# A four-layer decoder on eight cores: sums of the first experts moved to DVE, ternary weights into the pauses of attention, the gate convolution ahead of the output weights

## The edit

- Layer 0's attention: two more matmuls on zeros in the first warming block; the gate's convolution and the product for the context's variance stand ahead of `out_pe` on PE, each behind two matmuls on zeros; the context's first product stands behind the third projection instead of before it. The start of the inner convolution (scale and bias) goes from DVE to ACT.
- Layer 0's experts: all sums are DVE's. The two for expert e-1 stand between the two gate products of expert e.
- Ternary weights: POOL's nine steps are cut into six pieces, one behind each of the first six calls of `l1a_max_parts_pool`.

```diff
-WARM_START = 8
+WARM_START = 10
+        def early_clock_pe(pe):
+            zeros = expd[1][:, 0:P].bitcast(BF16)
+            pe.wait_ge(sig("filled"), 6)
+            for _ in range(2):
+                nc.tensor.matmul(bank[4].rearrange("p (n c) -> p n c", n=4), zeros[:, 0:P], zeros[:, 0:P].unsqueeze(1).broadcast_to([P, 4, P]),
+                                 start=True, stop=True)
         def l0a_pe(pe):
-            for i, j in enumerate(L0A_ORDER):
-                if i == 2:
-                    ctx_norm_pe(pe)
+            for j in L0A_ORDER:
                 nc.tensor.matmul(bank[j], w("l0a_in", P * j, P * j + P), x_all, start=True, stop=True).then_inc(sig("l0a_projected"), 1)
+            ctx_norm_pe(pe)
+            early_clock_pe(pe)
+            ctx_norm_pe_var(pe)
+            early_clock_pe(pe)
+            l0a_gate_pe(pe)
+        def l0a_inner_act(act):
+            act.wait_ge(sig("l0a_convolved"), 5)
+            nc.scalar.activation(a_inner, a_kv[:, 3:3 + T], ACT.Identity, scale=vec("l0a_iw3"), bias=vec("l0a_ib"))\
+                .then_inc(sig("l0a_biased"), 1)
         def l0a_dve(dve):
-            chain(dve, "dve", nc.vector.tensor_tensor(a_kv[:, 3:3 + T], a_conv(1), a_conv(2), ALU.mult))
-            chain(dve, "dve", nc.vector.tensor_scalar(a_inner, a_kv[:, 3:3 + T], vec("l0a_iw3"), vec("l0a_ib"), ALU.mult, ALU.add))
+            nc.vector.tensor_tensor(a_kv[:, 3:3 + T], a_conv(1), a_conv(2), ALU.mult).then_inc(sig("l0a_convolved"), 1)
             ctx_normed_dve(dve)
+            dve.wait_ge(sig("l0a_convolved"), 5)
+            dve.wait_ge(sig("l0a_biased"), 6)
...
         def l0f_dve(dve):
-            for e in range(2, E0 - 2):
+            for e in range(2, E0 - 1):
+                l0f_gate_dve(dve, e, 0)
                 for j in range(2):
-                    l0f_gate_dve(dve, e, j)
+                    l0f_add(dve, nc.vector, e - 1, j)
+                l0f_gate_dve(dve, e, 1)
                 l0f_weight_dve(dve, e)
                 if e == 4:
                     l1f_weights_dve(dve)
-            for j in range(2):
-                l0f_add(dve, nc.vector, E0 - 3, j)
-                l0f_gate_dve(dve, E0 - 2, j)
-            l0f_weight_dve(dve, E0 - 2)
         def l0f_pool(pool):
...
-            for e in range(1, E0 - 3):
-                for j in range(2):
-                    l0f_add(pool, nc.gpsimd, e, j)
         def l1a_pool(pool):
-            l1f_weights_pool(pool)
+            pool.wait_ge(sig("l1f_scales"), 1)
...
                     l1a_max_parts_pool(pool, step // 3 - 1)
+                    if step // 3 - 1 < 6:
+                        l1f_weights_pool(pool, (step // 3 - 1) // 2, (step // 3 - 1) % 2)
-        def l1f_weights_pool(pool):
-            pool.wait_ge(sig("l1f_scales"), 1)
-            for m in range(3):
+        def l1f_weights_pool(pool, m, half):
+            if half == 0:
                 chain(pool, "pool", nc.gpsimd.tensor_scalar(w_whole[:, :], w(L1F_W[m]), w_scale[:, m:m + 1], ROUND, ALU.mult, ALU.add))
                 chain(pool, "pool", nc.gpsimd.tensor_scalar(w_whole[:, :], w_whole[:, :], ROUND, 1.0, ALU.subtract, ALU.min))
+            else:
                 nc.gpsimd.tensor_scalar(tern[m][:, :], w_whole[:, :], -1.0, None, ALU.max).then_inc(sig("l1f_tern"), 1)
         def _(pe):
             l0a_pe(pe)
             out_pe(pe, 0)
-            ctx_norm_pe_var(pe)
-            l0a_gate_pe(pe)
             ctx_keys_pe(pe)
         def _(act):
             ctx_norm_act_rstd(act)
+            l0a_inner_act(act)
             out_act(act, 0)
```

More of the change, by code:

```diff
@@ L383, in l0a_pe @@
             loaded(pe, "l0a_in")
-            for i, j in enumerate(L0A_ORDER):
-                if i == 2:
-                    ctx_norm_pe(pe)
+            for j in L0A_ORDER:
                 nc.tensor.matmul(bank[j], w("l0a_in", P * j, P * j + P), x_all, start=True, stop=True).then_inc(sig("l0a_projected"), 1)
+            ctx_norm_pe(pe)
[3 more added lines that the diff above has]
+            l0a_gate_pe(pe)
         def l0a_out_pe(pe):
-            pe.wait_ge(sig("l0a_convolved"), 5)
+            pe.wait_ge(sig("l0a_convolved"), 6)
             for st in batch:
@@ L1128, in l0f_add @@
             if e >= 2:
-                eng.wait_ge(sig("l0f_summed"), 2 * (E0 - 4) if e == E0 - 3 else 2 * (e - 2) + j + 1)
+                eng.wait_ge(sig("l0f_summed"), 2 * (e - 2) + j + 1)
             issuer.tensor_tensor(l0f_sum[:, j, :], l0f_sum[:, j, :], gated[e % 2][:, j, :], ALU.add).then_inc(sig("l0f_summed"), 1)
```

## The program it belongs to

```python
# layer 0, attention: a gated convolution
u = x @ W_in + b_in                       # three parts of 128 channels
u = short_causal_conv(u, short_w, short_b)  # 3 taps, each channel by itself
gate, k, v = split(u)
y = (causal_conv(k * v, inner_w, inner_b) * gate) @ W_out + b_out   # 4 taps

# layer 0, feed-forward: 8 experts, the 2 best of each token
comb = renormalised_top2(softmax(x @ Wg.T))          # tokens x 8
h = sum(comb[:, e] * (value_e(x) * sigmoid(gate_e(x))) for e in range(8))
y = h @ Wo + bo * comb.sum()

# layer 1, feed-forward: weights rounded to -1, 0, 1
scale = 1 / max(mean(abs(w)), 1e-5)
w_t = clip(round(w * scale), -1, 1)
```

## Where the time went without the edit

| | |
|---|---|
| time, median of 3 runs | 314.79 us (314.61 to 314.79) |
| the profiled execution: its time, its span | 314.05 us, 312.3 us |
| spans of the eight cores | 309.6 to 312.3 us |
| PE busy | 282.3 us (90%) |
| DVE busy | 174.1 us (56%) |
| ACT busy | 153.3 us (49%) |
| POOL busy | 64.7 us (21%) |
| share of PE in the chain that ended last | 65% |
| share of DVE in it | 15% |

### One profiled run, no edit

One profiled execution on the slowest core, in us unless ns is written; L12 is line 12 of the kernel. 1 busy time (PEld: TensorE's weight loads), 2 busy tenths in 40 slices (PEclk: granted clock), 3 DMA queues, 4 the chain that ended last, 5 costly groups with the idle time before them and its releaser, 6 DMA issues.

```text
span 312.3 us, 4616 instructions; the slowest of 8 cores (309.6 to 312.3 us)
## 1 busy us (share of the span) xinstructions
PE 282.3 (90%) x1716; PEld 169.7 (54%) x1716; DVE 174.1 (56%) x370; ACT 153.3 (49%) x292; POOL 64.7 (21%) x112
## 2 busy tenths in 40 slices
PE   7797999999999889999988899988987899898987
PEld 2456987755556333343335489733453565455784
DVE  0555655267997577977842587248342217532552
ACT  1524654357544574655653365437742555423422
POOL 2600056942889602221300000000000000000000
PEclk9879999999999999999999999999999999999999
DMA  6998000000000014000000660000000000000000
GB/s 159 304 346 288 2 2 2 1 0 2 0 0 1 0 43 136 11 1 2 2 0 0 206 225 0 2 0 0 2 1 0 2 0 0 3 0 2 0 0 11
DMA packets 3222, 13.71 MB, mean 44 GB/s; under 512 B 768, under 2 KB 1280, under 8 KB 2816
## 3 DMA queue, kind: packets, MB, share of 16 engines
q1 hardware_dynamic: 3200, 13.42, 13.6%
HBM read 12.96 MB, written 0.46 MB: 43 GB/s over the span
## 4 chain that ended last, share of the span: by engine, by line
PE 65%; DVE 15%; ACT 11%; issue 4%; DMA 3%; SPq 1%; POOL 0%; DVEq 0%; ACTq 0%
PE psum L1041 9%; PE psum L850 5%; PE psum L218 4%; PE psum L786 4%; PE psum L1601 3%; DMA w_sb<-in_weights 3%; PE psum L230 3%; PE psum L799 3%; ACT squares L243 2%; PE psum L1548 2%; PE psum L2344 2%; PE psum L1564 2%; PE psum L1570 2%; PE psum L829 2%; PE psum L1553 2%
## 5 line engine op out<-in xcount | busy, mean ns | idle before, releaser
L218 PE MATMUL psum<-ident 128*128 128x512 bf16 x195 | 53.0, 380 | 0.5 <-DVE wide_out L1639 0.5
L1680 DVE TENSOR_REDUCE negmax<-psum 128x2 f32<-128x1024 f32 (+3 forms) x32 | 25.4, 821 | 6.9 <-PE psum L1553 6.7
L1041 PE MATMUL psum<-x_pad,w_sb 128*128 128x512 f32 x64 | 29.3, 595 | 0.0
L218 PEld LDWEIGHTS psum<-ident 128*128 128x128 bf16 x195 | 18.7, 99 | 16.9 <-issue 2.2
L896 DVE TENSOR_REDUCE smax<-psum 128x4 f32<-128x308 f32 x28 | 13.2, 473 | 14.3 <-PE psum L786 14.3
L850 PE MATMUL psum<-vals,probT 128*128 128x27 f32 (+7 forms) x148 | 20.4, 276 | 0.0
L786 PE MATMUL psum<-kheads,qT 128*128 128x308 f32 (+1 forms) x72 | 19.1, 384 | 0.4
L850 PEld LDWEIGHTS psum<-vals,probT 128*128 128x128 f32 (+1 forms) x148 | 18.4, 191 | 1.9 <-issue 1.8
L868 ACT ACTIVATE probT<-psum 128x640 f32<-128x640 f32 (+1 forms) x18 | 10.9, 608 | 14.5 <-PE psum L799 14.4
L874 ACT ACTIVATE expd<-soft 128x616 f32<-128x616 f32 (+1 forms) x18 | 10.8, 602 | 13.4 <-DVE soft L899 13.4
L1041 PEld LDWEIGHTS psum<-x_pad,w_sb 128*128 128x128 f32 x64 | 11.4, 190 | 10.5 <-issue 9.3
(11 more groups left out here) (397 smaller groups left out, 571.1 us busy)
## 6 DMA issues: line engine op xcount, KB each, us to landing
w_sb<-in_weights SPq DMA_DIRECT2D x1, 3264.0 KB, 13.2
w_sb<-in_weights SPq DMA_DIRECT2D x1, 2048.0 KB, 17.1
w_sb<-in_weights SPq DMA_DIRECT2D x1, 1104.0 KB, 20.1
w_sb<-in_weights SPq DMA_DIRECT2D x1, 896.0 KB, 9.6
w_sb<-in_weights SPq DMA_DIRECT2D x1, 832.0 KB, 21.7
w_sb<-in_weights SPq DMA_DIRECT2D x1, 720.0 KB, 22.8
w_sb<-in_weights SPq DMA_DIRECT2D x1, 704.0 KB, 11.0
ints_sb<-in_ints SPq DMA_DIRECT2D x1, 512.0 KB, 11.4
```

Of the source, the lines that this page charges most:

```text
L218: nc.tensor.matmul(bank[b].rearrange("p (n c) -> p n c", n=4), ident16[:, :], ident16[:, :].unsqueeze(1).broadcast_to([P, 4, P]), start=Tr ...
L1041: nc.tensor.matmul(bank[n], w("l0f_w1", 512 * e + P * blk, 512 * e + P * blk + P), x_all, start=True, stop=True)\
L1680: ins = nc.vector.tensor_reduce(negmax2[n % 2][:, i, :], round_banks("max", step)[:, :, at:at + l1a_len(i)], X, ALU.max, negate=True)
```

## A guess before measuring

The prediction took the kernel as bound by PE nearly everywhere. From 314.8 us, minus 3.3 in layer 0's attention, plus 0.5 in the experts and 0.4 in layer 1's attention, it came to 312.4 us, range 310.6 to 315.1.

## Measured

The edit saved 0.59% of the run time.

The changed kernel takes 312.51 us (median of 8 runs, 311.86 to 315.62), the kernel before 314.70 us in the same comparison (8 runs). The ratio is 0.9941, with a 95% interval of 0.9915 to 0.9966: faster by 0.6%. The profiled execution took 312.01 us, with a span of 310.2 us on its slowest core, core 6; before it was core 5 with 312.3 us. PE was busy for 280.8 us, DVE 174.3, ACT 153.7, POOL 49.7.

The account below looks back on a forecast made before the run.

Parts of the forecast that it names:

- The clock: Layer 0's attention: the gate convolution's six passes, at half clock after PE idled, fall from 4.98 to 2.7 us behind zeros.
- The order: Layer 0's attention: the gate's convolution starts at about 12 us, DVE's last product near 16.5 instead of 20.03.
- 3.3 us saved in layer 0's attention: Layer 0's attention: about 3.3 us saved, not more, as output weights, their copy and context's keys now come behind the gate.
- That PE keeps all of it: After layer 0's attention: PE keeps the whole saving of about 3.3 us, as what follows is one dependent chain.
- Plus 0.5 us in the experts: Layer 0's experts: DVE needs about 3.9 us per expert, runs level with PE and falls behind a little, +0.5 us.
- The relief that was forecast: Layer 0's experts: without POOL's sums beside them, two of DVE's weighting products fall from 2.27 to 1.28 us.
- Plus 0.4 us in layer 1's attention: Layer 1's attention: POOL gets two steps in a pause of as little as 2.52 us; the next cut may come late.
- The sum: Whole kernel: 314.8 - 3.3 + 0.5 + 0.4 = 312.4 us.
- the two costs: Layer 0's experts, +0.5 us, and layer 1's attention, +0.4 us.
- The strongest way to end slower: Layer 0's attention: the clock still falls before the gate's convolution, the saving is about nil, time 315.7 us; slower 0.15.

## Review

### Why the prediction was right, and which of its terms were mis-sized

The main cause of the gain is the granted clock of PE between 12.7 and 30 us, held up by four matmuls on zeros between the projections and the gate's convolution. With the matmuls on zeros alone (and the context's variance product moved between the four), and the old order of the rest, the kernel took 312.59 us against 314.57 before on the same chip (ratio 0.9944); the whole change took 312.51 against 314.70 (0.9941). With those four and the old first block, all else changed, it took 313.12 (ratio 0.9931), and with the first block alone lengthened and not those four, 314.24 (0.9988). In the profiled executions of the four kernels that have the four matmuls, the gate's convolution ran at full clock on 32 cores of 32; in those of the four that don't, on 22 of 32.

**The clock.** The forecast was that the gate's convolution ran at half clock because PE had been idle before it, and would take 2.7 us with zeros ahead of it. It took 2.77 us on the slowest core instead of 4.98, and the granted clock there went from 0.50 to 1.00. This step was right. That the pause alone decides is more than the traces bear out: with nearly the same pauses the clock fell on some cores and not on others (see the last part). The Trainium skill, in "TensorE: Matmul & The Clock Gate", section "What's actually happening", says that the clock is throttled by default and that activity releases it; the traces agree, since the same six passes took 4.98 us behind a pause of 2.3 us and 2.77 us behind the zeros.

**The order.** The forecast took the new order as part of the gain: the convolution starts at 12 us, ahead of the output weights. It started between 12.0 and 13.05 us. But with it put back behind the output weights and all else changed, the kernel took 313.04 us (ratio 0.9942) and the stretch from the first projection to the first normalised x was 17.35 us against 17.32. The gate's new place does not pay beyond the clock, so this step missed. Some 0.3 us of the stretch do not come from the zeros: on the quickest core it took 17.38 us before, 17.25 with the zeros alone, 16.95 with the whole change and 16.96 with the gate put back. The context's first product behind the third projection and ACT's step are what is left for it; they were not taken apart, and it is too little to show in the time.

Where the clock falls, the new order makes it cheaper. Without any of the added zeros and all else changed, the kernel took 313.48 us (ratio 0.9948), and the one core whose convolution ran at half clock needed 18.24 us for the stretch against 16.96 on a core like it at full clock, 1.3 us more; in the kernel before it was 2.5 to 3.9 us more (19.85 to 21.30 against 17.38). So each of the two, the zeros and the rest of the change to this layer, gives most of the same gain, and together they give little more. How much the order alone is worth stays open, as the intervals overlap: with it and the longer first block, but without the four zeros, the ratio was only 0.9988 (0.9954 to 1.0021).

**3.3 us saved in layer 0's attention.** This term was mis-sized: 2.1 us came. The step that missed was to take a saving read on one core, the slowest, for the saving of the kernel. On the slowest cores the stretch from the first projection to the first x did fall by 3.3 us, from 21.30 (core 5) to 17.96 (core 6). But the metric is the latest of eight cores. Before, core 5 was the latest although its weights had landed first, at 5.70 us, since it had half clock; after, the latest is a core whose weights landed at 6.93 us. On the other cores there was less to gain: core 6 had the full clock through the whole stretch before, did its last product there at 17.45 us and needed 17.38 us in all. The mean of eight cores fell by 2.0 us (19.31 to 17.32), and the slowest span by 2.1 (312.3 to 310.2).

That the slowest span fell by as much as that was also luck. In that execution of the kernel before, core 0 ended at 312.1 us, since it had half clock in a part of 160 to 170 us and took 71.84 us for layer 1's attention instead of 69.1. No core of the changed kernel's execution met it. It did meet one core each in the executions of four other kernels of this case and three cores in that of a fifth, which has the four zeros; the forecast had no term for it. Over all executions the mean span of a core is a steadier measure of the gain: 311.14 us before, 309.97 with the zeros alone on the same chip, 309.72 with the whole change, so 1.2 to 1.4 us for a core. Whether the change makes half clock at 160 us rarer stays open.

**That PE keeps all of it.** This step was right: the lead was 2.12 us at 61 us, 2.12 at 101 us, 1.98 us behind layer 1's attention, which took 0.14 of it, and 2.1 us at the end.

**Plus 0.5 us in the experts.** Nothing was lost: 40.10 us in both. DVE's period for an expert is 3.73 us by the starts of its gates (76.13 to 79.86), since an instruction starts some 0.1 us before the one ahead is done; the forecast had added durations to 3.9. PE's is 3.87 (77.40 to 81.27), so DVE, which did not wait from 73 to 97 us, did not fall behind. The relief that was forecast came too, two weighting products from 2.27 to 1.28 us, and pays for a part of the added sums. With the sums and the ternary weights alone changed, the ratio was 0.9992.

**Plus 0.4 us in layer 1's attention.** It was 0.14 us, 69.08 to 69.22, and came by another way than the forecast's. One cut did lose its pause of 2.52 us to POOL's two steps and came 0.2 us late (131.81 to 129.90, where the stage had a lead of 2.1), but DVE's work behind it kept the lead: its product at 137.51 us after is the one at 139.64 before, 2.13 us apart. That product, beside POOL's ternary step, then took 0.83 us instead of 0.42, and the next maxima started 1.95 us ahead (138.26 for 140.21), and no longer 2.13. The first two lines are of the kernel before, core 5, the others of the changed one, core 6:

```profile
139.64 0.42 DVE L1322 SCALAR_TENSOR_TENSOR big<-big,probT 128x256 f32<-128x256 f32 x1
140.21 1.29 DVE L1680 TENSOR_REDUCE negmax<-psum 128x2 f32<-128x768 f32 x2 [0.16 <-PE psum L1553]
...
137.51 0.83 DVE L1334 SCALAR_TENSOR_TENSOR big<-big,probT 128x256 f32<-128x256 f32 x1
138.26 1.27 DVE L1692 TENSOR_REDUCE negmax<-psum 128x2 f32<-128x768 f32 x2
```

**The sum.** 312.4 us came within 0.1 us of the measured 312.51, but its misses largely cancel: the gain was put 1.2 us too high, and the two costs together 0.8 us too high.

**The strongest way to end slower,** that the clock falls all the same, did not occur in the changed kernel's profile on any core, but it did on four cores of eight when the four zeros were left out and the longer first block stayed, and on one of eight without that block.

### What to carry to other kernels

Look at the granted clock of every core of a program that runs on many, in the stage in question, before pricing a change: the end is set by the core on which the clock fell, and a fix is worth the distance to the next slowest core, which may be slow in another stage, and not what the slowest core shows. Where PE waits in a dependent chain for data and then has dense work, put a few matmuls on zeros between its waits and measure that alone first; it may be the whole gain of a larger reordering. Moving sums from a waiting engine to another is free only as long as its period, read from start to start, stays under that of the engine that sets the pace.

### What the runs showed of the hardware

- The clock of PE is not the same for the same program. In one execution of the kernel before, cores 1, 2 and 5 ran the gate's convolution in 4.54, 5.00 and 4.98 us and the other five in 2.78. The pauses ahead of it differed too, but they don't decide alone: without the added zeros and all else changed, two cores did the same on PE up to the convolution, with waits of 1.43 and 1.46 us before the variance product and of 0.22 us before the convolution, started it at 11.66 and 11.61 us, and ran it in 4.51 and 2.81 us. The Trainium skill, in "TensorE: Matmul & The Clock Gate", section "What's actually happening", says that what the chip watches runs freely and that the same kernel varies with its phase at the start; the spread between the cores agrees with that.
- More activity early isn't enough later. With ten matmuls on zeros in the first block, but not the four behind it, the projections reached full clock on eight cores of eight (on five of eight in the changed kernel, with the same ten). The clock fell again on four of them, to a granted 0.50 from 12.7 to 15 us, though no single wait of PE there was longer than 1.5 us; two cores with waits as long, 1.46 and 1.50 us, kept it.
- DVE's products of two operands in SBUF took 2.27 us for two while POOL added, 1.28 without. The Trainium skill, in "SBUF — State Buffer", section "Who interferes with whom", says that a DVE instruction with two SBUF inputs contends with a POOL instruction that reads SBUF, and one with at most one such input outside the two-port modes doesn't. This trace agrees: beside POOL's ternary steps in the attention the product below took 0.83 us instead of 0.42. DVE's two maxima from PSUM right behind it, beside POOL's next step, took 1.27 us against 1.29 before, and all 32 instructions for maxima 25.4 us in total in both kernels.

The timeline of the changed kernel, core 6, DVE's product and POOL's steps beside it:

```profile
137.51 0.83 DVE L1334 SCALAR_TENSOR_TENSOR big<-big,probT 128x256 f32<-128x256 f32 x1
...
137.38 0.69 POOL L1815 TENSOR_SCALAR w_whole<-w_sb,w_scale 128x512 f32<-128x512 f32 x1
138.15 1.98 POOL L1816 TENSOR_SCALAR w_whole<-w_whole 128x512 f32<-128x512 f32 x1
```

Its group of maxima on the page:

```profile
L1692 DVE TENSOR_REDUCE negmax<-psum 128x2 f32<-128x1024 f32 (+3 forms) x32 | 25.4, 819 | 6.8 <-PE psum L1565 6.6
```
